# The residual stream of a four-layer transformer moved from VectorE additions into the output accumulation

## The edit

Each stage's output bank now begins with an fp32 matmul of the identity with x (`carry`), issued after the stage's projections and ahead of its first scores. The statistics and the normalisation of the next stage read that bank. VectorE writes the bank plus the next stage's bias row back to x behind the norm, instead of adding bank to x ahead of it. The bias addition on GpSimd is left only for the first stage.

```diff
+            def carry(st, tok):
+                if st.index:
+                    wait_taken(pe, STAGES[st.index - 1], ("out", tok))
+                else:
+                    pe.wait_ge(bias_added, 1)
+                if st.kind == "ff":
+                    wait_bank(st, ("out", tok))
+                elif tok == 0 and taken(st, ("out", 0)) > 1:
+                    pe.wait_ge(bank_taken[OUT_BANK], taken(st, ("out", 0)) - 1)
+                nc.tensor.matmul(out_view(st, tok), ident[:], x[:, tok], start=tok == 0 or st.kind == "ff", stop=False)
...
                 for what in st.pre:
                     project(st, what)
+                for tok in range(TT):
+                    carry(st, tok)
                 for s in range(st.steps):
...
+            def residual(st, tok):
+                return out_view(STAGES[st.index - 1], tok) if st.index else x[:, tok]
+
             def stats(st, tok):
-                nc.vector.bn_stats(bn[:, tok], x[:, tok]).then_inc(stats_made, 1)
-
-            def after_out(st, tok):
-                wait_taken(dve, st, ("out", tok))
-                stats(st.following, tok)
+                if st.index:
+                    dve.wait_ge(product_made, made(STAGES[st.index - 1], ("out", tok)))
+                nc.vector.bn_stats(bn[:, tok], residual(st, tok)).then_inc(stats_made, 1)
...
-                nc.vector.tensor_scalar(xn[:, tok], x[:, tok].rearrange(...
+                nc.vector.tensor_scalar(xn[:, tok], residual(st, tok).rearrange(...
...
-            def add_out(st, tok):
-                dve.wait_ge(bias_added, st.index + 1)
-                dve.wait_ge(product_made, made(st, ("out", tok)))
-                nc.vector.tensor_tensor(x[:, tok], out_view(st, tok), x[:, tok], ALU.add)\
+            def keep_residual(st, tok):
+                if not st.following:
...
+                new = st.following.index
+                dve.wait_ge(rows_in[new % 2], 16 * (new // 2 + 1))
+                nc.vector.tensor_tensor(x[:, tok], out_view(st, tok), rows[:, new % 2], ALU.add)\
                     .then_inc(bank_taken[bank_of(st, ("out", tok))], 1)
...
-                    for step in (lambda tok: add_out(st, tok), lambda tok: after_out(st, tok),
-                                 lambda tok: mean_var(new, tok)):
+                    for step in (stats, mean_var):
...
+                for tok in range(TT) if new else []:
+                    keep_residual(st, tok)
...
-                    add_bias(st.following)
```

More of the change, by code:

```diff
@@ L617, in _ @@
                 if c[0] == "w" and c[1] >= 2 and c[2] == 0:
-                    sp.wait_ge(bias_added, c[1] - 1)
+                    if c[1] == 2:
+                        sp.wait_ge(bias_added, 1)
+                    for tok in range(TT) if c[1] > 2 else []:
+                        wait_taken(sp, STAGES[c[1] - 3], ("out", tok))
                     sp.dma_start(rows[:, c[1] % 2], A["out_b"][c[1]].partition_broadcast(P))\
@@ L863, in project_out @@
                 for tok in toks:
[L864 to L868, removed]
                     for t in tiles:
@@ L878, in project_out @@
                                        [tall[:, p, t, tok * P:(tok + 1) * P] for p in range(2)],
-                                       [w[p][:, t] for p in range(2)],
-                                       t == 0 and (tok == 0 or st.kind == "ff"),
+                                       [w[p][:, t] for p in range(2)], False,
                                        t == nt - 1 and (tok == TT - 1 or st.kind == "ff"))
@@ L1105, in normalise @@
                 dve.wait_ge(rstd_made, norm_index(st, tok))
-                nc.vector.tensor_scalar(xn[:, tok], x[:, tok].rearrange("p (d c) -> p d c", d=DT), mv[:, tok, 0:1], rstd[:, tok:tok + 1], ALU.subtract,
+                nc.vector.tensor_scalar(xn[:, tok], residual(st, tok).rearrange("p (d c) -> p d c", d=DT), mv[:, tok, 0:1], rstd[:, tok:tok + 1], ALU.subtract,
                                         ALU.mult).then_inc(xn_made, 1)
@@ L1274, in low_heads @@
                         bias=col(bias, t) if bias else None).then_inc(bank_taken[bank_of(st, ("ot", i))], 1)
-            def add_out(st, tok):
-                dve.wait_ge(bias_added, st.index + 1)
-                dve.wait_ge(product_made, made(st, ("out", tok)))
-                nc.vector.tensor_tensor(x[:, tok], out_view(st, tok), x[:, tok], ALU.add)\
+            def keep_residual(st, tok):
+                if not st.following:
+                    dve.wait_ge(product_made, made(st, ("out", tok)))
+                    nc.vector.tensor_copy(x[:, tok], out_view(st, tok))\
+                        .then_inc(bank_taken[bank_of(st, ("out", tok))], 1)
+                    return
+                new = st.following.index
+                dve.wait_ge(rows_in[new % 2], 16 * (new // 2 + 1))
+                nc.vector.tensor_tensor(x[:, tok], out_view(st, tok), rows[:, new % 2], ALU.add)\
                     .then_inc(bank_taken[bank_of(st, ("out", tok))], 1)
@@ L1416, in _ @@
                     for tok in range(TT):
-                        add_out(st, tok)
                         if not new:
+                            keep_residual(st, tok)
                             continue
-                        wait_taken(dve, st, ("out", tok))
                         stats(new, tok)
@@ L1431, in _ @@
                 else:
-                    for step in (lambda tok: add_out(st, tok), lambda tok: after_out(st, tok),
-                                 lambda tok: mean_var(new, tok)):
+                    for step in (stats, mean_var):
                         for tok in range(TT):
-                            step(tok)
+                            step(new, tok)
                     add_eps(new, 0, TT)
@@ L1473, in powers, with add_bias @@
                                         ALU.pow).then_inc(rstd_made, toks)
[L1475 to L1479, removed]
+            def add_bias():
+                pool.wait_ge(rows_in[0], 16)
+                pool.wait_ge(xn_made, TT)
+                nc.gpsimd.tensor_tensor(x[:], x[:], rows[:, 0].unsqueeze(1).to_broadcast([P, TT, D]), ALU.add)\
                     .then_inc(bias_added, 1)
@@ L1505, in _ @@
                     low_weights(WEIGHT_CHUNKS[n])
-            add_bias(STAGES[0])
+            add_bias()
             for st in STAGES:
```

## The computation

```python
h = _modulate(_ln(x), shift, scale)          # per stage
q, k, v = ...                                # projections, 16 heads
out = _attend(_heads(q), _heads(k), _heads(v))
x = x + (out @ W_proj + b_proj)              # the residual
...
x = x + (gelu(h3 @ W_fc1 + b_fc1) @ W_fc2 + b_fc2)
```

## The kernel as it stood

| | |
|---|---|
| median of 3 runs | 494.27 us (493.52 to 510.3) |
| profiled execution: span of its slowest core | 498.3 us (cores 482.2 to 498.3) |
| TensorE matmul busy | 391.2 us (79%) |
| VectorE busy | 350.3 us (70%) |
| ScalarE busy | 274.3 us (55%) |
| GpSimd busy | 183.2 us (37%) |
| chain that ended last | PE 38%, DVE 36%, ACT 15%, issue 3%, DMA 3%, POOL 3% |

### One profiled run, no edit

One profiled execution on the slowest core, in us unless ns is written; L12 is line 12 of the kernel. 1 busy time (PEld: TensorE's weight loads), 2 busy tenths in 40 slices (PEclk: granted clock), 3 DMA queues, 4 the chain that ended last, 5 costly groups with the idle time before them and its releaser, 6 DMA issues.

```text
span 498.3 us, 10060 instructions; the slowest of 8 cores (482.2 to 498.3 us)
## 1 busy us (share of the span) xinstructions
PE 391.2 (79%) x3868; PEld 297.6 (60%) x3868; DVE 350.3 (70%) x776; ACT 274.3 (55%) x630; POOL 183.2 (37%) x118
## 2 busy tenths in 40 slices
PE   1888698776974899998769798686767687787777
PEld 1556367555863567775759576475454566674646
DVE  3669787677868355666587585999586557985854
ACT  1656578238552489882464425765283626872823
POOL 1749567027325167661530231570130410601010
PEclk9999799899795788888667888879797879897979
DMA  7934655021506036550210212600030304000000
GB/s 168 303 92 129 207 141 170 1 55 43 170 2 179 1 110 190 177 168 3 55 42 3 67 51 64 223 23 2 1 95 1 96 1 139 1 3 0 1 2 22
DMA packets 13479, 39.90 MB, mean 80 GB/s; under 512 B 1483, under 2 KB 4472, under 8 KB 13432
## 3 DMA queue, kind: packets, MB, share of 16 engines
q1 hardware_dynamic: 13432, 39.25, 27.3%
HBM read 38.99 MB, written 0.26 MB: 79 GB/s over the span
## 4 chain that ended last, share of the span: by engine, by line
PE 38%; DVE 36%; ACT 15%; issue 3%; DMA 3%; POOL 3%; SPq 1%; DVEq 0%; ACTq 0%; POOLq 0%
PE bank L562 11%; PE bank L564 10%; PE bank L563 10%; DVE turned L1084 6%; ACT probs L1013 5%; DVE neg_max L1244 5%; DVE keys L1132 3%; PE bank L814 3%; DVE tall L1238 3%; DVE mod_raw L1286 2%; DVE tall L1236 2%; ACT turned L1021 2%; DMA key_tile<-in_ctx_t 2%; PE bank L850 2%; DMA staging<-in_mod_w 2%
## 5 line engine op out<-in xcount | busy, mean ns | idle before, releaser
L1013 ACT ACTIVATE probs<-bank,neg_max 128x256 f32<-128x256 f32 (+1 forms) x256 | 85.0, 415 | 50.5 <-DVE neg_max L1244 49.5
L1244 DVE TENSOR_REDUCE neg_max<-bank 128x2 f32<-128x512 f32 (+1 forms) x96 | 58.9, 615 | 31.4 <-PE bank L564 30.5
L1084 DVE TENSOR_TENSOR turned<-bank,turned 128x512 f16<-128x512 f32 (+1 forms) x96 | 64.9, 676 | 13.9 <-ACT turned L1021 13.4
L814 PE MATMUL bank<-ident,probs 128*128 128x128 f32 (+1 forms) x384 | 65.4, 301 | 6.0 <-DVE turned L1084 3.9
L1472 POOL TENSOR_TENSOR rstd<-var_eps,minus_half 128x2 f32<-128x2 f32 (+1 forms) x15 | 9.7, 646 | 163.4 <-DVE var_eps L1101 163.4
L1021 ACT CAST turned<-bank 128x512 f16<-128x512 f32 (+1 forms) x96 | 56.8, 604 | 7.9 <-PE bank L814 7.9
L814 PEld LDWEIGHTS bank<-ident,probs 128*128 128x128 f32 (+1 forms) x384 | 47.7, 157 | 14.5 <-issue 11.5
L936 ACT ACTIVATE hidden<-bank,shift,gain 128x128 f32<-128x128 f32 x24 | 10.9, 455 | 82.4 <-PE bank L664 82.4
L1450 POOL TENSOR_TENSOR self_w<-staging,self_w 128x1024 f16<-128x1024 f32 x18 | 38.6, 2146 | 48.0 <-ACT self_w L926 46.9
L1450 POOL TENSOR_TENSOR cross_w<-staging,cross_w 128x1024 f16<-128x1024 f32 (+1 forms) x21 | 44.1, 2099 | 27.9 <-ACT cross_w L926 27.4
L1450 POOL TENSOR_TENSOR ff_w<-staging,ff_w 128x1024 f16<-128x1024 f32 x18 | 38.4, 2133 | 37.1 <-ACT ff_w L926 36.5
(11 more groups left out here) (195 smaller groups left out, 1274.0 us busy)
## 6 DMA issues: line engine op xcount, KB each, us to landing
staging<-in_w SPq DMA_DIRECT2D x58, 512.0 KB, 4.8
staging<-in_mod_w SPq DMA_DIRECT2D x11, 512.0 KB, 3.9
rows<-in_out_b SPq DMA_DIRECT2D x12, 128.0 KB, 5.3
x<-in_x SPq DMA_DIRECT2D x1, 256.0 KB, 2.7
staging<-in_w SPq DMA_DIRECT2D x1, 256.0 KB, 6.6
out_dram<-x SPq DMA_DIRECT2D x2, 128.0 KB, 1.7
cond<-in_cond SPq DMA_DIRECT2D x1, 128.0 KB, 4.3
cos_t<-in_cos_t SPq DMA_DIRECT2D x1, 128.0 KB, 7.5
```

The costliest lines, as they stand in the source:

```text
L814: last = nc.tensor.transpose(g[0:n, i * N + qt * P:i * N + (qt + 1) * P], probs[:, ring, at:at + n], ident[:])
L1013: last = nc.scalar.activation(probs[:, ring, r * w:(r + 1) * w], bank(st, ("scores", u))[:, r * w:(r + 1) * w], ACT.Exp, bias=neg_max[:, m ...
L1084: return nc.vector.tensor_tensor(o, src, high, ALU.subtract)
L1244: nc.vector.tensor_reduce(neg_max[:, (st.unit0 + u) % 4, 0:rows_n], s, AXX, ALU.max, negate=True)\
```

## Timing with the edit

New time over old: 1.0138, so slower.

| | before | after |
|---|---|---|
| device time, median | 494.83 us | 500.6 us (498.87 to 504.58) |
| ratio to before, with 95% interval | 1 | 1.0138 (1.0094 to 1.0182) |
| span of the slowest core in the profiled execution | 498.3 us | 496.9 us |

The account below looks back on a forecast made before the run. Bound by the serial chain from last output matmul through residual additions and norm to the TensorE turn; 4.5 us saved there against about 4.5 us of fp32 matmuls sums to about zero: 494 us, range 489 to 498.5.

Parts of the forecast that it names:

- the copies back to x fall into VectorE's idle time: All copies of the residual back to x run while VectorE idles behind the hidden split, so they were priced at nothing.
- 0.85 us a stage where paid: Two fp32 matmuls ahead of first scores, mostly paid in four big attention and two small self stages: about 4.5 us.
- 0.75 us per attention boundary: Taking both residual additions off the norm chain saves about 0.75 us at each of about five attention boundaries.
- not every boundary pays: No gain where clock-keeping matmuls (2.10 us) end last before the turn, or at 95 us, where value projections cover the norm.
- Behind the feed-forward stages: Token halves are chained apart there, so dropping the additions saves about 0.4 us at each of two boundaries.
- 4.5 us saved: Sum over the norm chains: five attention boundaries at 0.75 us and two feed-forward ones at 0.4 us.
- the forecast of no change: Whole kernel: saving and matmul cost sum to about zero; within 2% was given 0.91.

## Review

### Why the prediction was wrong

**The main cause.** The change was slower because it holds the two output banks of each feed-forward stage longer. The write-back of x stands behind the norm and the split of the normalised input, and TensorE's next projections need these two banks: three waits of 0.95, 1.59 and 1.60 us on core 3, 4.1 us in all, and behind them TensorE at 1.2 GHz for some us (on all eight cores in the self attentions of layers 2 and 3, on five in that of layer 1). With the write-back moved right behind each half's normalisation, and nothing else changed, the kernel took 491.0 us, a ratio of 0.9932 (0.9907 to 0.9956) to the original kernel, where the change as made had 1.0138 (1.0094 to 1.0182). The three self attention stages behind a feed-forward stage fell from 169.39 to 159.29 us in sum (159.88 in the original). With the fp32 matmuls taken out in both, the late write-back still made the difference of 1.0069 to 0.9921, so the wait does not hang on the matmuls.

**The step that failed.** The forecast said that the copies back to x fall into VectorE's idle time behind the split of the normalised input. They do: behind the copies VectorE sat idle for another 4.36 us in the self attention of layer 2. But the copy is also the release of a bank. In the original kernel the residual addition released it ahead of the norm; in the change the release comes a whole norm later, and the ring of seven banks comes round to it at the second and third projection. The forecast asked who is busy, not what the moved instruction holds. The forecast was 494 us, and neither it nor its upper bound of 498.5 us had a term for this wait: the copies were put at nothing.

The Trainium skill, Perfetto Trace Analysis, in Optimizing Tensor Performance under Matmuls, says that independent groups of matmuls should rotate through PSUM banks, so that the emptying of one overlaps the matmuls of the next. This trace agrees, from the other side: the kernel rotates through seven banks, and where the product that comes seven places later met a bank not yet emptied, TensorE stood for 1.59 us.

**The clock as part of it.** That an idle TensorE pays again behind its idle time was no term either. In s2 (the self attention of layer 2) of the changed kernel it was busy for 0.77 us of the 2 us stretch in which its clock began to fall, and then ran for about 6 us at 1.2 GHz, with 0.31 us a matmul instead of 0.22 (core 3). The Trainium skill, TensorE: Matmul & The Clock Gate, Part 1, states that the slow clock is the default and that activity lifts it; the trace agrees in direction, the clock being 0.50 behind the wait on all eight cores, and 1.00 in the same stretch on five of eight with the write-back moved early. On the other three it fell there without the wait, and with the wait filled by seven matmuls of zeros it fell on all eight. So in that stage the fall does not hang on the wait alone. What stands ahead of it with and without the wait is an idle time of 2.0 us, in which TensorE waits for the normalisation of the second half; that this makes the clock fall is not shown.

**The fp32 matmuls.** The forecast priced them at 0.85 us a stage where paid, about 4.5 us in all. Taking them out of the changed kernel (which then lacks the residual) gave 497.61 us and a ratio of 1.0069 instead of 1.0138, about 3.4 us by the ratios, whose intervals touch. Ahead of the first scores they cost, without the wait, 0.87 us in the self attention of layer 1 (7.53 against 6.66 us from the norm's power to the first scores), but only 0.43 in those of layers 2 and 3. And with the early write-back they cost nothing in the total: 0.9932 with them, 0.9921 without. So the price was sound in the self attention of layer 1 and twice too high in those of layers 2 and 3, and the sum was too large.

**The saving on the norm chain.** The forecast had 0.75 us per attention boundary. The two additions went, and the GpSimd power came 0.72 us earlier behind the last output product (1.44 us instead of 2.16). But the normalisation reads the bank and took 0.54 instead of 0.41 us. From the last output product to the turn it was 2.77 us instead of 3.37, so 0.60 us is left. The Trainium skill, VectorE: DVE Perf Modes, in Why PSUM operands drop a tier, says that a PSUM operand of fp32 keeps VectorE at its base rate; the normalisation's 0.54 against 0.41 us goes that way. The forecast that not every boundary pays held in the main: ahead of the cross attentions of layers 2 and 3 the turn began 1.2 us behind the start of the power in the original kernel, and 1.7 to 1.8 us behind it on 15 of 16 cases after, so that TensorE, still at work on zeros, kept most of the gain: 0.17 us of it was left (3.20 instead of 3.37). Behind the feed-forward stages the forecast had 0.4 us. By the median of the eight cores the turn of the second half came 0.40 us earlier at one such boundary (2.62 instead of 3.02 us behind the last output product) and 0.08 us later at the two others (3.10 instead of 3.02).

**Size and sign.** With wait and matmuls out (and with them the residual), what is left of the change is 0.9921, a gain of about 0.8% or 3.9 us, where the forecast had 4.5 us saved. So the forecast of no change came from a saving that was about right in its sum and a price that was too high; the missing wait made it a loss.

### What to carry to other kernels

When an instruction that empties a buffer is moved behind a chain, look up who takes that buffer next, in a ring by counting its places, and not only whether the engine that runs it has time. Let the release follow the last read directly: here the write-back right behind each normalisation turned +1.4% into -0.7% with no other edit. A wait of TensorE can cost more than its length: here the clock that fell behind it took another 1.6 us ahead of the first scores in the self attentions of layers 1 and 3.

### What was not expected

- The feed-forward stage of layer 1 was shorter with the fp32 matmuls than without. With them it took 23.49 us in the changed kernel and 24.84 us with the write-back moved early, at a granted clock of 0.93 to 1.00 on every core. With the matmuls taken out it took 25.81 us (late write-back, 0.87 to 1.00) and 26.08 us (early, 0.87 on every core); the original took 25.91 us. Its time goes with the clock: the one core without matmuls that had 1.00 took 22.86 us, and those of the changed kernel at 1.00 took 22.6 to 23.0. That the matmuls hold the clock there is not shown; it would fit their costing nothing in the total.
- Keeping the clock up in one place lost it in another. With four or seven matmuls of zeros put into the waits, the self attention of layer 1 became 1.6 us shorter and the cross attention behind it 1.2 us longer; in layer 3 the first scores came 1.6 us earlier and the stage became 0.4 us shorter. The kernel took 499.46 us, against 500.6 without the zeros.
- In the self attention of layer 1 of the original kernel six of eight cores agree within 0.01 us at 58.88 us. So the stages of eight cores resolved an effect that the two profiled spans, 498.3 and 496.9 us, showed with the wrong sign.
